# Local attention on eight cores: the values product by token, sums divided out behind it, the norm's deviation by two products, and rewritten lists

## The edit

The probabilities are no longer multiplied. They are transposed as they come, and become the stationary operand of the values product, whose result then has tokens in the partitions; VectorE multiplies it by the inverse sums on its way out of PSUM, TensorE transposes it (eight transposes of 128x128 for an item), and ScalarE copies it. A half of the values product is now one parity of the heads, all of whose products read the same 64 rows, and not one half of the head pairs with both parities in turn. The deviation of the norm comes from two accumulated products with halves of the centring matrix instead of from a shifted copy, a mean product and a subtraction. The lists of all four engines are in another order, with other lags, and the entry is in other steps. GpSimd's list loses its multiply. The columns of the values' weights are in the order of the heads.

```diff
+            dve.wait_ge(keep["made"], 5)
+            for n in range(2):
+                rows = slice(n * D // 2, (n + 1) * D // 2)
+                dve.tensor_tensor(keep["half_centring"][rows, n, :], keep["ident"][rows, :], keep["mean"][rows, :], ALU.subtract)
...
-    LAST_LAG = 7
+    LAST_LAG = 12
...
-        prob = f.sb("prob", [P, HEADS, SLOTS])
+        prob = f.sb("prob", [P, NPAIR, 2, SLOTS])
...
-        def weigh(eng, done, s, half, lag):
-
-            i = item(s, lag)
-            if i is None:
-                return
-            heads = slice(half * 2 * HQ, (half + 1) * 2 * HQ)
-            eng.wait_ge(rsum_done, i * 2 + half + 1)
-            eng.tensor_tensor(prob[:, heads, :], prob[:, heads, :], rsum[:, heads].unsqueeze(2).broadcast_to([P, 2 * HQ, SLOTS]),
-                              ALU.mult).then_inc(done, 1)
...
-                pe.wait_ge(t_out, copies("p", half, i) + 1)
+                pe.wait_ge(t_out, max(copies("p", g, i) for g in range(2)) + 1)
                 pe.wait_ge(vwin_in[i % 2], 128 * (i // 2 + 1))
-                need(pe, o_out, 2 * i + half)
-                win = vwin[:, i % 2, :, :]
-                seen = [(win[0:DH, 2, :], win[DH:P, 2, :]), (vtok[0:DH, u, 0, :], win[DH:P, 0, :]),
-                        (win[0:DH, 1, :], win[DH:P, 1, :]), (win[0:DH, 0, :], vtok[DH:P, u, 1, :])]
-                for k in range(HQ):
-                    pair = half * HQ + k
+                need(pe, o_scaled, 2 * i + half)
+                rows = slice(half * DH, (half + 1) * DH)
+                win = vwin[rows, i % 2, :, :]
+                pairs = (vtok[rows, u, half, :], win[:, 0, :])
+                seen = [win[:, 2, :], pairs[half], win[:, 1, :], pairs[1 - half]]
+                for k in range(NPAIR):
+                    cols = slice(k * DH, (k + 1) * DH)
                     for w in range(WPB):
-                        for par in range(2):
-                            rows = slice(par * DH, (par + 1) * DH)
-                            last = pe.matmul(bankO[rows, k * P + w * WIN:k * P + (w + 1) * WIN], seen[w][par][:, pair * DH:(pair + 1) * DH],
-                                             pT[rows, pair, w * WIN:(w + 1) * WIN], start=True, stop=True, skip_group_check=True)
+                        queries = slice(w * WIN, (w + 1) * WIN)
+                        last = pe.matmul(bankO[queries, cols], pT[rows, k, queries], seen[w][:, cols], start=True, stop=True,
+                                         skip_group_check=True)
                 last.then_inc(av_ps, 1)
...
-            def mean(s, lag):
-                i = item(s, lag)
-                if i is None:
-                    return
-                pe.wait_ge(xs2_done, 2 * (i + 1))
-                pe.matmul(psLN, keep["mean"][:, :], xs2[:, :], start=True, stop=True).then_inc(mean_ps, 1)
+            def deviation(s, lag):
+                i = item(s, lag)
+                if i is None:
+                    return
+                pe.wait_ge(x_att, i + 1)
+                for n in range(2):
+                    at = 1 - n + (i % UNITS) * P
+                    last = pe.matmul(psDev, keep["half_centring"][:, n, :], xa[:, at:at + P], start=(n == 0), stop=(n == 1))
+                last.then_inc(dev_ps, 1)
...
             for s in steps():
-                u = entering(s, 5)
+                u = entering(s, 12)
+                if u is not None:
+                    entry.pe_variance(pe, 2 * u)
+                turn_qk(s, 1, 3)
+                output(s, 5)
+                project_qk(s, 0, 2)
+                turn_p(s, 0, 4)
+                deviation(s, 5)
+                project_qk(s, 1, 2)
+                u = entering(s, 12)
                 if u is not None:
                     entry.pe_spread(pe, 2 * u)
-                project_v(s, 0, 1)
-                turn_qk(s, 1, 1)
-                turn_qk(s, 0, 1)
-                output(s, 3)
-                project_qk(s, 0, 0)
-                project_v(s, 1, 1)
-                mean(s, 3)
-                turn_p(s, 0, 2)
-                u = entering(s, 5)
+                turn_qk(s, 0, 3)
+                variance(s, 5)
+                turn_qk(s, 2, 3)
+                project_qk(s, 2, 2)
+                turn_qk(s, 3, 3)
+                project_qk(s, 3, 2)
+                spread(s, 5)
+                turn_p(s, 1, 4)
+                scores(s, 3)
+                u = entering(s, 12)
                 if u is not None:
                     entry.pe_variance(pe, 2 * u + 1)
-                turn_qk(s, 2, 1)
-                variance(s, 3)
-                project_qk(s, 1, 0)
-                values(s, 0, 2)
-                spread(s, 3)
-                turn_qk(s, 3, 1)
-                u = entering(s, 5)
+                gates(s, 5)
+                u = entering(s, 12)
                 if u is not None:
                     entry.pe_spread(pe, 2 * u + 1)
-                u = entering(s, 5)
+                u = entering(s, 12)
                 if u is not None:
                     entry.pe_candidate(pe, u)
-                project_qk(s, 2, 0)
-                gates(s, 3)
-                scores(s, 1)
-                u = entering(s, 4)
+                values(s, 0, 4)
+                ups(s, 5)
+                u = entering(s, 11)
                 if u is not None:
                     pe.wait_ge(v_out, NV * ITEMS)
                     entry.pe_deviation(pe, u)
-                turn_p(s, 1, 2)
-                project_qk(s, 3, 0)
-                ups(s, 3)
-                u = entering(s, 4)
-                if u is not None:
-                    entry.pe_variance(pe, 2 * u)
-                values(s, 1, 2)
-                ffn_output(s, 3)
+                project_v(s, 0, 2)
+                values(s, 1, 4)
+                turn_o(s, 0, 4)
+                ffn_output(s, 5)
+                turn_o(s, 1, 4)
+                project_v(s, 1, 2)
...
-                act.wait_ge(av_ps, 2 * i + half + 1)
+                src = copied(i, "o", half)
 
                 need(act, wo_ps, i)
-                act.activation(oT[:, 4 * half:4 * half + 4, :], bankO[:, :].rearrange("p (k t) -> p k t", k=4),
-                               ACT.Copy).then_inc(o_out, 1)
+                act.activation(oT[:, 4 * half:4 * half + 4, :], src, ACT.Copy).then_inc(t_out, 1)
...
+            def scale_o(s, half, lag):
+                i = item(s, lag)
+                if i is None:
+                    return
+                dve.wait_ge(av_ps, 2 * i + half + 1)
+                dve.wait_ge(rsum_done, i + 1)
+                if i:
+
+                    dve.wait_ge(t_ps, copies("o", half, i - 1) + 1)
+                sums = rsum[:, half * NPAIR:(half + 1) * NPAIR].unsqueeze(2).broadcast_to([P, NPAIR, DH])
+                dve.tensor_tensor(o[:, half, :].rearrange("p (h e) -> p h e", e=DH), heads_of(bankO), sums, ALU.mult).then_inc(o_scaled, 1)
...
-                dve.wait_ge(x_att, i + 1)
-                need(dve, centred, i)
-                for part, src in halves(xa, u):
-                    dve.tensor_copy(xs2[part, :], src).then_inc(xs2_done, 1)
 
             def centre(s, lag):
                 i = item(s, lag)
                 if i is None:
                     return
-                dve.wait_ge(mean_ps, i + 1)
+                dve.wait_ge(dev_ps, i + 1)
 
                 need(dve, scaled, i)
-                dve.tensor_tensor(yc[:, :], xs2[:, :], psLN, ALU.subtract).then_inc(centred, 1)
+                dve.tensor_copy(yc[:, :], psDev).then_inc(centred, 1)
...
             dve.memset(xa[:, 0:1], 0.0).then_inc(ready, 1)
             for s in steps():
-                squares(s, 1, 1)
-                rotate_cos(s, 1, 1)
-                u = entering(s, 6)
-                if u is not None:
-                    entry.dve_normed(dve, u)
-                rotate_sin(s, 1, 1)
-                u = entering(s, 5)
+                u = entering(s, 10)
                 if u is not None:
                     dve.wait_ge(x_ffn, ITEMS - UNITS + u + 1)
                     entry.dve_total(dve, u)
-                squares(s, 2, 1)
-                rotate_cos(s, 2, 1)
-                next_weights(s, (0, 1), 1)
-                next_weights(s, (4, 5), 2)
-                maximum(s, 2)
-                offset(s, 2)
-                hidden(s, 0, 4)
-                hidden(s, 1, 4)
-                hidden(s, 2, 4)
-                u = entering(s, 5)
+                copy_v(s, 0, 3)
+                if s - 2:
+                    shift_unit(s, 2)
+                next_weights(s, (2, 3), 3)
+                attended(s, 5)
+                copy_v(s, 1, 3)
+                u = entering(s, 10)
                 if u is not None:
                     entry.dve_floor(dve, 2 * u)
-                rotate_sin(s, 2, 1)
-                rotate_cos(s, 3, 1)
-                squares(s, 3, 1)
-                u = entering(s, 5)
+                centre(s, 5)
+                rotate_cos(s, 0, 2)
```

(119 more changed lines are left out.)

122 lines of the change are left out of this document (56 added, 66 removed).

## What the kernel has to compute

```python
for i in range(6):        # 16 heads of 64, windows of 32 tokens, float32
    x = attn_layer(shift_tokens(x), Wqkv[i], q_scale[i], k_scale[i], Wo[i]) + x
    x = ffn_layer(shift_tokens(x), ln_g[i], ln_b[i], W1[i], b1[i], W2[i], b2[i]) + x

# attn_layer: q and k normalised and rotated; every window of 32 queries sees 64 keys
attn = jax.nn.softmax(sim, -1)
out = jnp.einsum('bhwij,bhwje->bhwie', attn, bv2)
return out.transpose(0, 2, 1, 3).reshape(b, n, INNER) @ Wo

# ffn_layer
mu = x.mean(-1, keepdims=True)
var = ((x - mu) ** 2).mean(-1, keepdims=True)
xn = (x - mu) / jnp.sqrt(var + 1e-05) * g + bln
a, gate = jnp.split(xn @ W1 + b1, 2, -1)
return a * jax.nn.gelu(gate, approximate=False) @ W2 + b2
```

## Where the time went without the edit

| quantity | before |
|---|---|
| median of 3 runs | 950.75 us (950.3 to 1011.5) |
| profiled execution | 954.89 us |
| its span on the slowest core | 952.8 us |
| spans of all cores | 935.4 to 952.8 us |
| PE busy over the span | 813.4 us, 85% |
| VectorE busy | 797.7 us, 84% |
| ScalarE busy | 630.8 us, 66% |
| GpSimd busy | 439.5 us, 46% |

### Profiler output for the unedited kernel

The page is one execution under the profiler, slowest core; times in us unless marked ns, Lnnn a source line. Parts: engine busy times, 40 slices in busy tenths (PEclk is TensorE's granted clock), DMA queues, the critical chain, the costliest instruction groups (busy, mean ns, idle before and its releaser), DMA issues. The chain is left out here.

```text
span 952.8 us, 43748 instructions; the slowest of 8 cores (935.4 to 952.8 us)
## 1 busy us (share of the span) xinstructions
PE 813.4 (85%) x17856; PEld 669.1 (70%) x17858; DVE 797.7 (84%) x3242; ACT 630.8 (66%) x2426; POOL 439.5 (46%) x455
## 2 busy tenths in 40 slices
PE   7679889889989988998998867888888888888686
PEld 3357778878867877887887756666766776766553
DVE  7678787898788887889887349999999999999675
ACT  2148788889877997898998625555555555555333
POOL 0299978779978987898897110000000000000112
PEclk9779899999999997999999865555555555555599
DMA  5214133131413313142242010000000000000000
GB/s 153 53 35 132 27 95 106 37 88 40 130 36 89 103 35 88 46 125 55 64 115 56 3 30 4 4 5 4 4 5 4 4 5 4 5 4 5 2 0 12
DMA packets 26568, 43.10 MB, mean 45 GB/s; under 512 B 6504, under 2 KB 9600, under 8 KB 26368
## 3 DMA queue, kind: packets, MB, share of 16 engines
q1 hardware_dynamic: 26368, 40.31, 15.5%
HBM read 21.15 MB, written 0.26 MB: 22 GB/s over the span
## 5 line engine op out<-in xcount | busy, mean ns | idle before, releaser
L1803 DVE TENSOR_SCALAR sb_rec_scaled_w<-sb_keep_lru_w,sb_rec_state 128x128 f32<-128x128 f32 x1024 | 246.7, 281 | 1.5
L973 POOL TENSOR_TENSOR sb_lay_rn<-sb_lay_floor,sb_keep_power 128x8 f32<-128x8 f32 x96 | 161.4, 1681 | 7.3 <-ACT sb_lay_prob L845 6.0
L587 PE MATMUL ps_lay_bankA<-sb_keep_wqkv,sb_lay_xs 128*128 128x512 f32 x432 | 138.7, 440 | 15.5 <-DVE sb_lay_rotb L1108 8.5
L1849 DVE TENSOR_TENSOR_SCAN sb_rec_state<-sb_rec_factor,sb_rec_state 128x2 f32<-128x2 f32 x1024 | 143.7, 160 | 9.2 <-ACT sb_rec_factor L1709 5.2
L845 ACT ACTIVATE sb_lay_prob<-ps_lay_bankS,sb_lay_nmax,sb_lay_rn 128x64 f32<-128x64 f32 x384 | 150.0, 419 | 0.5 <-DVE sb_lay_nmax L1151 0.2
L981 POOL TENSOR_TENSOR sb_lay_rot<-sb_lay_rot,sb_lay_rotb 128x512 f32<-128x512 f32 x96 | 126.5, 1319 | 31.8 <-DVE sb_lay_rotb L1108 31.8
L688 PEld LDWEIGHTS ps_lay_bankO<-sb_lay_pT,sb_keep_vwin 64*64 64x64 f32 x2304 | 95.6, 137 | 15.3 <-issue 11.8
L688 PE MATMUL ps_lay_bankO<-sb_lay_pT,sb_keep_vwin 64*64 64x32 f32 x2304 | 101.4, 222 | 3.4 <-issue 2.9
L587 PEld LDWEIGHTS ps_lay_bankA<-sb_keep_wqkv,sb_lay_xs 128*128 128x128 f32 x432 | 76.6, 201 | 31.8 <-DVE sb_lay_rotb L1108 12.8
L1496 PE MATMUL ps_keep_a0even<-sb_rec_factor,sb_rec_scaled_w 128*32 128x1 f32 x2040 | 72.9, 202 | 27.3 <-ACT sb_rec_factor L1709 7.3
L688 PE MATMUL ps_lay_bankO<-sb_lay_pT,sb_keep_vtok 64*64 64x32 f32 x768 | 93.7, 222 | 0.9 <-issue 0.9
(11 more groups left out here) (348 smaller groups left out, 1936.6 us busy)
## 6 DMA issues: line engine op xcount, KB each, us to landing
sb_keep_vwin<-sb_keep_vtok SPq DMA_DIRECT2D x96, 128.0 KB
sb_keep_wraw<-att_wqkv SPq DMA_DIRECT2D x36, 256.0 KB, 4.6
sb_keep_vwin<-sb_keep_vtok SPq DMA_DIRECT2D x96, 64.0 KB
sb_lay_wo<-att_wo SPq DMA_DIRECT2D x6, 512.0 KB, 4.6
sb_lay_w<-ffn_w SPq DMA_DIRECT2D x6, 384.0 KB, 4.8
sb_keep_wraw<-moe_w SPq DMA_DIRECT2D x6, 256.0 KB, 4.4
sb_lay_w<-ffn_w SPq DMA_DIRECT2D x6, 192.0 KB, 4.6
sb_keep_scale<-att_scale SPq DMA_DIRECT2D x6, 128.0 KB, 5.3
```

The source lines that it names most:

```text
L587: last = pe.matmul(bank[:, :], xs[a][:, i % 2, :], wqkv[c][:, j, :], start=(n == 0), stop=(n == 2))
L973: pool.tensor_tensor(rn[:, i % 2, j, :], floor[:, i % 2, j, :], keep["power"][:, 0:1].broadcast_to([P, HB]), ALU.pow).then_inc(rn_done, 1)
L1803: dve.tensor_scalar(scaled_w[n][:, t % 2, :], w[:, W_HF[n], :], v[n][:, t:t + 1], None, ALU.mult).then_inc(kept_scaled[n], 1)
L1849: dve.tensor_tensor_scan(state[n][:, BEFORE:TO, t + 1], factor[n][:, :, t], state[n][:, V:TO + 1, t], 0.0, ALU.mult, ALU.add).then_inc(v_d ...
```

## Forecast, written ahead of the run

The prediction took TensorE to bound the layers' stage: -1.0 us an item over 24 items gave -24 us, the entry about +14, a freer drain perhaps -3. Net -13 us: 938 us, range 915 to 972.

## Measured

The kernel now needs 4.0% more time.

| | before | after |
|---|---|---|
| median, runs side by side | 953.6 us (4 runs) | 995.64 us (4 runs, from 989.37) |
| profiled execution, its span | 954.89 us, 952.8 us | 1010.74 us, 1009.0 us |
| spans of all cores | 935.4 to 952.8 us | 980.4 to 1009.0 us |
| PE busy over the span | 813.4 us, 85% | 840.4 us, 83% |
| VectorE, ScalarE, GpSimd busy | 797.7, 630.8, 439.5 us | 768.5, 625.8, 406.4 us |

The ratio after to before is 1.0399 [1.0317, 1.0482]: slower. The profiled execution of after was the slowest of its four, 15 us above their median, so the size of the change is told by the ratio, which is taken from the fast executions alone.

What follows compares the result with a forecast made beforehand.

Steps and rivals of the forecast that it cites:

- The limit: Layers' stage: TensorE sets the pace, busy 94 to 96 us of every 100, above VectorE and ScalarE.
- Values at 13 to 16 ns a record, -1.7 us an item: TensorE's values product: 128 records an item take about 1.9 us, not 4; counted as -1.7 for staying in one row group.
- The rival that the prediction named: Values tiles in one row group overlap too little: 31 ns/record, item +0.7 us, about 978 us (over 2% slower: 0.17).
- Eight transposes +0.9, a second deviation product +0.2, less idle -0.4: TensorE, us an item: added transposes and deviation product cost time; ending two waits, with what hangs on them, returns 0.4.
- the two waits it named: TensorE idle in 200 us: 3.4 us for the shifted copy, 3.0 us of weight loads awaiting normalised probabilities; both end.
- Sum -1.0 an item, 24 items: -24 us: Layers' stage: the values, transposes, deviation product and idle terms net -1.0 us an item, over 24 items.
- The entry, +14 us with 3 given back by a freer drain: Entry of units 0 and 1, both chains now behind the last item: about +14 us, perhaps 3 returned.

## Afterwards

### Why the prediction was wrong

The prediction was 938 us, a gain of 13; the change made the kernel slower, 1.0399 [1.0317, 1.0482] times before, 995.64 us. The main cause of the loss is that with the change's lists the weight loads of the next layer run just while TensorE passes through the scores and the values, its densest stretch of instructions. TensorE's instructions come in blocks of 256 over the same DMA engines. In the dense stretch a block is used up in 2.6 us (the median ahead of the long stops), and the next packet waits behind the loads: it starts 4.9 us behind the border before it. TensorE stops for 2.4 to 6.7 us, 5 to 8 times a core between 100 and 480 us, and then runs at half the granted clock for up to 14 us (70.4 us a core in 19 items, 23.6 before). An item with any half clock takes 22.7 us, one without 18.6, and 94 of 152 had some, where the old kernel had 39. With only the issue of those loads held back until the values of the item before were done, the kernel took 964.3 us, ratio 1.0057 [1.0013, 1.0101]; time at half clock fell from 70.4 to 3.8 us, and an item from 21.23 to 18.59 us. That takes 3.4 of the 4.0 per cent.

What is left of the loss is the difference of three things, each measured: the entry of the recurrence, which now stands behind the last item (+18.0 us), a slower start (+8.4 us to the first item's end), and the items, which with the loads moved take 18.59 us against before's 19.99 (-26.5 us in 19), mostly because fewer of them are at half clock than even in the old kernel (13 of 152 against 39). The change itself had taken out the wait behind which most of the old kernel's half clock began.

Point by point:

- **The limit.** TensorE was said to limit the layers, at 94 to 96 us busy of 100. Right: in after it is busy for 91 of 100, and all other engines are less busy too, so that its stops cost time.
- **Values at 13 to 16 ns a record, -1.7 us an item.** The rate was right: a half took 1.03 us for 64 records, 16 ns, where it had taken 2.05. The new form alone, in the lists of before, gave 924.7 us (0.966 [0.960, 0.972]) and 1.37 us an item, of which 1.04 in items with no half clock; less than the 1.7 forecast. The rival that the prediction named, that the rate would stay at 31 ns, did not happen: its 978 us, nearest to what was measured, rested on a mechanism that was not there.
- **Eight transposes +0.9, a second deviation product +0.2, less idle -0.4.** A group of transposes is followed by the next product 0.4 to 0.5 us later, as before, and the two waits it named are gone. But the net of these and the values, -1.0 us an item, was too much: items with no half clock went from 18.93 to 18.57 us. The short stops at borders take some of it: with the loads moved the stops still come to 19.4 us a core, where the old kernel had 11.4, some 0.4 us an item. The wait for the shifted copy was counted at no more than its length. In the old kernel 18 of 29 stretches at half clock, 109 of 164 us on eight cores, begin within 2 us behind such a wait, so its removal also took up to 0.36 us an item of half clock with it, by an estimate (half of 109 us, over eight cores and 19 items). The new half clock hid this.
- **The step that failed: "Sum -1.0 an item, 24 items: -24 us", a sum of work alone.** It gave no term to TensorE's waits for its own instructions and none to the clock. The row that the prediction used for the rate of the scores had a stop of 0.91 us that ended in "issue". It was subtracted and not asked about. It was the wait for a block of instructions, on record 443 + 60 x 256. The new lists put scores and values close behind each other and brought DMA traffic to them: 15 to 18 stops a core between 100 and 480 us, 5 to 8 of them over 2.3 us, where the old kernel has 7 to 10 and none or one. What came out is +23.6 us in 19 items, where -19 was forecast.
- **The entry, +14 us with 3 given back by a freer drain.** Right in kind and 7 us too small. Put behind the end in the old kernel, with nothing else changed, it took the gap from 1.5 to 19.5 us and the kernel to 974.0 us (1.0207 [1.0136, 1.0278]). The prediction took half of 14.8 us for a chain; the two took 7.5 and 8.4 us (600.97 to 608.45, 608.71 to 617.15) and 3.4 us more pass until the first step. The drain gave nothing back: the last four items took 68.7 us, 68.6 before.
- **The start.** No term was given to it. The stretch from the first projection to the first item's end grew by 9.4 us. GpSimd prepares constants of the last block before the first rotary sums; with that four steps later the stretch was 4.4 us shorter. The other 5 us were not taken apart.

What stays open is why the old kernel's loads, which also run beside its scores, leave its stops short. The DMA engines were 0.43 to 0.63 busy ahead of them, but the packets that ended these stops had started 0.9 us (median) behind the border before, not 4.9. A difference in timing stands in the two traces: between 100 and 480 us the new kernel (core 3) issues the first of each of its nine batches of weights 2.4 to 3.3 us ahead of the scores, so that a packet asked for in the dense stretch finds the loads ahead of it; the old one (core 2) issues them between 1.7 us ahead of the scores and 0.9 us behind their start. That this is the reason was not tried in the old kernel. Some 5 us of the start were not explained either.

### What to carry to other kernels

Where an engine issues many short instructions, look up the idle time that ended in "issue", even where it is one row of 0.9 us: if it falls at a fixed distance in instructions, it is the fetch, and large loads that run beside it can lengthen it (2.94 us against 1.24 at the same border). Issue prefetches of weights at a point of the list where TensorE has long instructions, by a wait on the product ahead of it; here two such waits were worth 3.4 per cent. Count a stop or a wait of TensorE at more than its length where half clock follows it. And when work is taken out from between the last items of a stage and put behind them, price it as a chain with nothing beside it (18 us here), not as a share of what it took in the mix.

### What the runs showed of the hardware that had not been expected

- A block of TensorE's instructions (256 records, one packet of 16,384 bytes) is fetched over the DMA engines and waits behind other traffic: 1.24 us stop at a DMA share of 0.02, 2.94 us at 0.89, for the same 124 and 4 records.
- A stop of about 3 us can cost more than itself: each of the 61 stops over 2.3 us had half clock at its end or within 2.2 us behind it. In the stop of 2.94 us the granted clock was 1.00 ahead of it and 0.50 to 0.53 in the two windows of 7 us behind it, with 81 and 84 records in them, against 160 in 7 us where the stop was short.
- A wait of 1.6 us for another engine can do the same: behind 18 of the old kernel's 35 waits of over 1 us for the shifted copy half clock began within 2 us.
- With 64 rows, one stationary of 128 columns is dearer than four of 32: 1.93 us for 8 products, against 1.03 us for 32 products with as many multiplications, spread over four column tiles that share their rows.
